# Splitting projected units straight from the bank, and another order of operand transfers

**Profile.** The page is one execution under the profiler, slowest core; times in us unless marked ns, Lnnn a source line. Parts: engine busy times, 40 slices in busy tenths (PEclk is TensorE's granted clock), DMA queues, the critical chain, the costliest instruction groups (busy, mean ns, idle before and its releaser), DMA issues.

```text
span 2107.9 us, 39031 instructions
## 1 busy us (share of the span) xinstructions
PE 1960.6 (93%) x10784; PEld 730.5 (35%) x10784; DVE 1681.9 (80%) x3636; ACT 1308.9 (62%) x2656; POOL 363.4 (17%) x449
## 2 busy tenths in 40 slices
PE   6999669999999999999999999999999999699994
PEld 4555313333333233233323333332333332255552
DVE  6999667989999799789979988987999998243445
ACT  4666306777777677677767776776777777511222
POOL 4666440110000001010000000110000001110112
PEclk9999858999999999999999999999999999899997
DMA  4888994566654545566654454565665410000002
GB/s 163 322 315 277 252 156 59 67 75 74 77 72 61 62 61 68 65 72 75 81 68 61 61 62 61 68 76 65 71 77 70 61 65 15 25 10 20 20 0 80
DMA packets 115880, 184.06 MB, mean 87 GB/s; under 512 B 17248, under 2 KB 85344, under 8 KB 115424
## 3 DMA queue, kind: packets, MB, share of 16 engines
q1 hardware_dynamic: 114960, 179.55, 49.3%
q10 hardware_dynamic: 720, 2.11, 0.3%
HBM read 115.18 MB, written 61.68 MB: 84 GB/s over the span
## 4 chain that ended last, share of the span: by engine, by line
PE 77%; issue 6%; DVE 6%; DMA 3%; POOL 3%; ACT 3%; SPq 1%; DVEq 0%; ACTq 0%; POOLq 0%
PE ps L922 23%; PE ps L901 20%; PE ps L944 17%; PE ps L939 4%; PE ps L1041 4%; PE ps L1050 4%; PE ps L1020 3%; DVE rest L1099 2%; ACT probs L740 1%; POOL self_st L573 1%; DVE mx_c L1220 1%; DMA kc_d<-kc_st 1%; DVE v_st L1112 1%; DMA q_sb<-neg 1%; POOL kc_st L573 1%
## 5 line engine op out<-in xcount | busy, mean ns | idle before, releaser
L740 ACT ACTIVATE probs<-ps 128x512 f32<-128x512 f32 (+4 forms) x2176 | 1040.1, 572 | 416.8 <-PE ps L901 416.8
L1220 DVE TENSOR_REDUCE mx_c<-ps 128x1 f32<-128x512 f32 x1536 | 956.7, 680 | 103.3 <-PE ps L944 99.6
L944 PE MATMUL ps<-kc_sb,cq_sb 96*128 96x512 bf16 x1536 | 543.3, 391 | 0.6 <-DVE mx_c L1220 0.4
L922 PE MATMUL ps<-probs,v_sb 128*17 128x512 f32 (+4 forms) x4352 | 540.7, 569 | 1.3 <-issue 0.2
L901 PE MATMUL ps<-cq_sb,kc_sb 98*128 98x512 bf16 (+1 forms) x1664 | 541.1, 380 | 0.7 <-issue 0.3
L1209 DVE CUSTOM_DVE_ANT_0 ps<-ps,mask_qk 128x128 f32<-128x128 f32 (+3 forms) x512 | 235.9, 518 | 79.6 <-PE ps L939 74.4
L944 PEld LDWEIGHTS ps<-kc_sb,cq_sb 96*128 96x128 bf16 x1536 | 123.8, 97 | 462.2 <-issue 217.5
L599 POOL TENSOR_SCALAR_AFFINE_SELECT probs<-probs 128x512 f32<-128x512 f32 x128 | 81.2, 634 | 881.7 <-ACT probs L740 881.6
L901 PEld LDWEIGHTS ps<-cq_sb,kc_sb 98*128 98x128 bf16 (+1 forms) x1664 | 161.9, 99 | 184.8 <-ACT probs L740 50.4
L901 PE MATMUL ps<-q_sb,k_sb 98*128 98x256 bf16 (+3 forms) x512 | 127.6, 318 | 32.6 <-DMA q_sb<-neg 18.9
L939 PE MATMUL ps<-k_sb,q_sb 96*128 96x128 bf16 (+3 forms) x512 | 138.0, 327 | 14.6 <-DVE mx_s L1209 13.5
(11 more groups left out here) (97 smaller groups left out, 1563.6 us busy)
## 6 DMA issues: line engine op xcount, KB each, us to landing
kc_sb<-kc_d SPq DMA_DIRECT2D x192, 200.1 KB, 8.4
kc_d<-kc_st SPq DMA_DIRECT2D x16, 1200.8 KB, 5.5
v_d<-v_st SPq DMA_DIRECT2D x8, 2312.0 KB, 10.7
v_sb<-v_d SPq DMA_DIRECT2D x32, 578.0 KB, 13.6
k_sb<-k_d SPq DMA_DIRECT2D x192, 64.0 KB, 8.4
q_sb<-q_d SPq DMA_DIRECT2D x192, 64.0 KB, 7.9
cq_sb<-cq_d SPq DMA_DIRECT2D x192, 64.0 KB, 8.9
ctx_in<-in_ctx_t SPq DMA_DIRECT2D x8, 800.5 KB, 13.0
```

The costliest lines, as they stand in the source:

```text
L740: nc.scalar.activation(buf[0:keys, h, lo:T], ps[0:keys, h, lo:T], ACT.Exp, scale=float(1.0 / np.sqrt(D))).then_inc(probs_ready, 1)
L922: mm = nc.tensor.matmul(ps[32 * h:32 * h + DA, ACC_BANK, lo:T], v_sb[g % 2][0:keys, t, h, :], buf[0:keys, h, lo:T], start=first, stop=last ...
L944: mm = nc.tensor.matmul(bank[:, :], cq_sb[ng][0:ROWS, h, qt * P:(qt + 1) * P], kc_sb[ng][0:ROWS, h, c * BANK:(c + 1) * BANK], start=True, ...
L1220: nc.vector.tensor_reduce(out=mx_c[:, c, qt * G + h:qt * G + h + 1], in_=bank[:, :], op=ALU.max, axis=AX.X).then_inc(used, 1)
```

**Timings so far.**

| what | before |
|---|---|
| device time, median of 3 | 2107.07 us (2105.27 to 2109.34) |
| span of the profiled execution | 2107.9 us |
| TensorE / VectorE / ScalarE / GpSimd busy | 93% / 80% / 62% / 17% |
| wait of the chain from 211.57 us for a store of context keys | 22.94 us |
| wait of the chain from 295.81 us for the row of maxima | 21.78 us |
| median time from issue to landing, context-key load | 8.4 us |

**Reference program.**

```python
x = x + _L0_xattn_ref(_layernorm(x, axis=-1), ctx_512, ...)
x = x + _L0_ffn_ref(_layernorm(x, axis=-1), ...)

def _L0_xattn_ref(x, cross_input, Wk, bk, Wq, bq, ...):
    q, k, v = _heads(x @ Wq + bq), _heads(x @ Wk + bk), _heads(x @ Wv + bv)
    y = softmax(causal(q k^T * scale)) @ v
    qc = _heads(x @ Wcq + bcq)
    kc, vc = _heads(cross_input @ Wck + bck), _heads(cross_input @ Wcv + bcv)
    y = y + softmax(qc kc^T * scale) @ vc
    return y @ Wp + bp
```

**Patch.** ScalarE writes the first part from the bank. VectorE takes bank plus bias minus the first part in one instruction, straight from PSUM, and so releases the bank. ScalarE writes the second part as a cast of that rest, one unit later in its order. GpSimd's subtraction stays. The tile `full` goes. A score operand's row d of slot n moves from partition 16n + d to 6d + n, for keys and queries alike. The first step's loads are issued slot by slot between the stores of the batch before the last, and the first row of maxima between the loads of the second and the third step.

```diff
--- before.py
+++ after.py
@@ -117,7 +117,6 @@
             stats = sb(sa, "stats", [P, NQ, 6])
             mv = sb(sa, "mv", [P, NQ, 2])
             lnt = sb(sa, "lnt", [P, 4, NQ])
-            full = [sb(sa, f"full{i}", [P, T]) for i in range(CUT_RING)]
             rest = [sb(sa, f"rest{i}", [P, T]) for i in range(CUT_RING)]
             kc_st = [sb(sa, f"kc_st{i}", [P, PARTS, S], BF16) for i in range(NC)]
             self_st = [sb(sa, f"self_st{i}", [P, PARTS, T], BF16) for i in range(3 * NC)]
@@ -175,7 +174,7 @@
         xt_ready = sem("xt_ready")
         unit_ready = sem("unit_ready")
         unit_evacuated = sem("unit_evacuated")
-        rest_made = sem("rest_made")
+        part1_made = sem("part1_made")
         part2_made = sem("part2_made")
         part3_made = sem("part3_made")
         v_ready = sem("v_ready")
@@ -387,7 +386,7 @@
             def load_ctx(b, half):
                 sp.dma_start(ctx_in[half][:, :], ctx_t[b]).then_inc(ctx_loaded[half], 16)
 
-            def store_a(b, half):
+            def store_a(b, half, between=lambda: None):
                 for place, u in enumerate(UNIT_ORDER):
                     if u < KC_UNITS and u % NCH != NCH - 1:
                         continue
@@ -401,6 +400,7 @@
                         n, m = divmod(u - KC_UNITS, NC)
                         sp.dma_start(self_d[n][:, bass.ds(b * C + m * P, P), :].rearrange("q r t -> r q t"),
                                      self_st[n * NC + m][:, :, :]).then_inc(self_stored[n * NC + m], 16)
+                    between()
 
                 sp.wait_ge(v_evacuated, b * V_UNITS + V_UNITS + 2)
                 sp.dma_start(v_d[bass.ds(b * HG, HG)].rearrange("g p n -> p g n"),
@@ -422,12 +422,13 @@
 
                     load_ctx(b + 2, half)
 
-            def load_qk(s, slot):
+            def load_qk(s, slot, slots=range(SLOTS)):
                 r0 = s * GR
-                for n in range(SLOTS):
+                for n in slots:
                     for dst, src, part in ((kc_sb, kc_d, K_PART[n]), (k_sb, self_d[1], K_PART[n]),
                                            (q_sb, self_d[0], Q_PART[n]), (cq_sb, self_d[2], Q_PART[n])):
-                        sp.dma_start(dst[slot][n * D:(n + 1) * D, :, :],
+
+                        sp.dma_start(dst[slot][n:ROWS:SLOTS, :, :],
                                      src[part, bass.ds(r0, GR), :].rearrange("(h d) t -> d h t", d=D)
                                      ).then_inc(qk_loaded[slot], 16)
 
@@ -478,15 +479,22 @@
 
             for stored in kc_stored + self_stored:
                 sp.wait_ge(stored, 32)
-            load_qk(0, 0)
+
+            slots = iter(range(SLOTS))
+
+            def load_next_slot():
+                for n in slots:
+                    load_qk(0, 0, [n])
+                    break
+
+            store_a(B - 2, 0, load_next_slot)
             sp.wait_ge(v_stored[0], 32)
             load_v(0, 0)
-            for half in range(2):
-                store_a(B - 2 + half, half)
+            store_a(B - 1, 1)
             wait_phase_a(sp)
-            for s in range(1, HG - 1):
-                load_qk(s, s)
+            load_qk(1, 1)
             max_rows(0, 0, unit_of(-1, 0, SMAX_T))
+            load_qk(2, 2)
             batch_b(0, True, False)
             with sp.Fori(1, B - 1) as b:
                 batch_b(b, False, False)
@@ -660,7 +668,6 @@
 
         @block.scalar
         def _(act):
-            act.sem_inc(unit_evacuated, UNIT_RING)
             act.sem_inc(gates_read, GATES)
             act.dma_start(wctx[:, :, :], w_ctx).then_inc(wctx_loaded, 16)
             act.dma_start(cols[:, :], b_cols).then_inc(wctx_loaded, 16)
@@ -682,11 +689,22 @@
                     act.wait_ge(t_ready, b * NC + k + 1)
                     nc.scalar.activation(xt[:, k, :], ps[:, k, :], ACT.Copy).then_inc(xt_ready, 1)
 
+            def second(b, half, place):
+                u = UNIT_ORDER[place]
+                if u < KC_UNITS:
+                    c0, w = CHUNKS[u % NCH]
+                    st = kc_st[u // NCH][:, :, c0:c0 + w]
+                else:
+                    w = T
+                    st = self_st[u - KC_UNITS][:, :, :]
+                act.wait_ge(unit_evacuated, b * UNITS + place + 1 + UNIT_RING)
+                nc.scalar.activation(st[:, 1, :], rest[(half * UNITS + place) % CUT_RING][:, 0:w],
+                                     ACT.Copy).then_inc(part2_made, 1)
+
             def batch_a(i, half, last):
                 b = i * 2 + half
                 for place, u in enumerate(UNIT_ORDER):
                     n = b * UNITS + place
-                    at = (half * UNITS + place) % CUT_RING
                     bank = 2 + (half * UNITS + place) % UNIT_RING
                     if place == XHAT_AT and not last:
                         normalise_x(b + 1, 1 - half)
@@ -706,9 +724,11 @@
                         act.wait_ge(self_stored[which * NC + m], b * 16 + 16)
                     act.wait_ge(unit_ready, n + 1)
 
-                    act.wait_ge(rest_made, n + 1)
-                    nc.scalar.activation(full[at][:, 0:w], ps[:, bank, 0:w], ACT.Identity, bias=bias)
-                    nc.scalar.activation(first, ps[:, bank, 0:w], ACT.Identity, bias=bias).then_inc(unit_evacuated, 1)
+                    nc.scalar.activation(first, ps[:, bank, 0:w], ACT.Identity, bias=bias).then_inc(part1_made, 1)
+
+                    if place:
+                        second(b, half, place - 1)
+                second(b, half, UNITS - 1)
                 if not last:
 
                     act.wait_ge(v_ready, (b + 1) * V_UNITS)
@@ -1077,7 +1097,7 @@
 
         @block.vector
         def _(dve):
-            dve.sem_inc(rest_made, CUT_RING)
+            dve.sem_inc(unit_evacuated, UNIT_RING)
             dve.sem_inc(v_evacuated, 2)
 
             for k in (kc_sb[0], k_sb[0]):
@@ -1087,19 +1107,22 @@
 
                 n = b * UNITS + place
                 at = (half * UNITS + place) % CUT_RING
+                bank = 2 + (half * UNITS + place) % UNIT_RING
                 if u < KC_UNITS:
-                    c0, w = CHUNKS[u % NCH]
-                    st = kc_st[u // NCH][:, :, c0:c0 + w]
+                    m, (c0, w) = u // NCH, CHUNKS[u % NCH]
+                    col = COL_CK + m
+                    first = kc_st[m][:, 0, c0:c0 + w]
                 else:
+                    which, m = divmod(u - KC_UNITS, NC)
                     w = T
-                    st = self_st[u - KC_UNITS][:, :, :]
-                dve.wait_ge(unit_evacuated, n + 1 + UNIT_RING)
+                    col = (COL_Q, COL_K, COL_CQ)[which] + m
+                    first = self_st[u - KC_UNITS][:, 0, :]
+                dve.wait_ge(part1_made, n + 1)
 
                 dve.wait_ge(part3_made, n + 1)
-                nc.vector.tensor_tensor(out=rest[at][:, 0:w], in0=full[at][:, 0:w], in1=st[:, 0, :],
-                                        op=ALU.subtract).then_inc(rest_made, 1)
-                dve.wait_ge(rest_made, n + 1 + CUT_RING)
-                nc.vector.tensor_copy(st[:, 1, :], rest[at][:, 0:w]).then_inc(part2_made, 1)
+                ins = nc.vector.scalar_tensor_tensor(out=rest[at][:, 0:w], in0=ps[:, bank, 0:w], scalar=cols[:, col:col + 1],
+                                               in1=first, op0=ALU.add, op1=ALU.subtract)
+                ins.then_inc(unit_evacuated, 1)
 
             def values(b, i, half, j):
                 bank = 6 + (half * V_UNITS + j) % 2
```

**After the run.** Faster: a run takes 2.3% less time than it did.

The changed kernel takes 2058.32 us (median of 4 runs, 2056.01 to 2060.49) against 2106.61 us before (median of 4): a ratio of 0.9767, 95% interval 0.9753 to 0.9781, or 48.3 us less. The forecast was 2061 us, in a range of 2042 to 2080. The span of the profiled execution is 2058.7 us.

A forecast was written before the change was run, and what follows sets the result against it. With VectorE relieved of its cast, the transfers were to pace the projections, at 25.5 us a batch. Savings of 14 + 13 + 19 = 46 us gave a forecast of 2061 us, range 2042 to 2080 us.

The forecast's parts named there:

- VectorE paced the projections, and taking its cast away relieves them: Projection phase: VectorE, busy 37.66 of 40 us, sets the 27.8 us batch; without the cast it needs about 16 us.
- The forecast's price for the cast: Projection phase: the cast taken off VectorE costs 0.74 us a unit, 10.3 us a batch of 14 units.
- The pace then passes to the transfers, at 25.5 us a batch: Projection phase: transfers, busy 0.90 of the time, set the pace; 25.0 us at full share, counted as 25.5.
- The term: Projection phase: 2.3 us less in each of six batches, 14 us in all.
- The last two batches fall from 69.9 to 57 us: End of projections: loads dealt between stores and spread over more partitions, their own bytes included, give 13 us less.
- The wait of 18.9 us for the row of maxima goes with the order of transfers: Hand-over to attention: with only one step's loads ahead of the row, the first scores' wait goes, 19 us.
- Spreading a load over partitions makes it faster: Last two projection batches: spreading loads over more partitions was named beside dealing them between stores, within the 57 us expected.
- Other partitions change nothing inside the attention: Attention phase: the loads are not what is waited for, so other partitions change nothing there.
- The forecast's rival, interleaved rows that load more slowly: Attention: slower loads bring rows of maxima 2 us late in 32 steps, costing 64 us, near 2125 us; slower chance 0.03.
- The three terms: Six projection batches 14 us, last two batches 13 us, hand-over to attention 19 us: 46 us less.

**Why the prediction was right, but for the engine that paces the projections.**

The main cause of the gain is that the score operands' loads became fast. Each transfer wrote 16 neighbouring partitions; interleaved, it writes every sixth partition of 96. A load of context keys then lands in 3.1 us instead of 8.4. That line alone made the kernel 24.4 us faster, half of the 48.3; taken out of the changed kernel, it cost 20.5 to 22.3 us, by the runs that it is compared with. The order of transfers alone was worth 15.8 us, the split on VectorE and ScalarE alone 10.9 us.

**VectorE paced the projections, and taking its cast away relieves them: right.** With half of the contraction of six units a batch left out of the kernel before, TensorE lost work and a batch stayed at 27.77 us. The split alone brought it to 25.80. The forecast's price for the cast, 10.3 us a batch, held: VectorE's busy time fell from 26.3 to 16.1 us a batch. But nearly half of that price was waiting for GpSimd and not casting: of the 69.9 us of 95 casts, 32.6 are what 41 of them took beyond the 0.37 or 0.43 us of an undisturbed one, 4.8 us a batch.

**The pace then passes to the transfers, at 25.5 us a batch: this step failed.** It passed to TensorE. The chain of waits through a batch of the changed kernel holds TensorE alone, and one batch of its instructions back to back is 25.6 us. With the same half of the contraction left out of the changed kernel a batch fell to 22.4 us, and the transfers moved 377 GB/s against the 330 or so of the changed kernel: they were not at their limit. The number, 25.5 against 25.80, was near by chance. The forecast had set TensorE's 39 busy us of 40 aside as inflated by waits; of the 27.77 us of a batch only about 2 were not back-to-back work. And it took the busy share of the transfers, 0.90, as a scale whose full mark is the limit. The term measured 10.5 us up to the sixth batch's store, against the forecast 14.

**The last two batches fall from 69.9 to 57 us: right in direction, mis-sized.** They took 50.2 us. The forecast charged for the loads' own bytes, again as if the transfers were the limit. TensorE was busy without a gap from 181.95 to 228 us, nearly to the end of both: its turning of rows starts at 171.91 and 197.66 us, 25.75 us apart. No part alone reached this: 59.2 us with the interleaved rows alone, 61.0 with the order alone, 69.4 with the split alone, and 59.2 with split and order; the other two pairs were not run. In the kernel before, the slow loads and the stores share one queue, so a store issued behind them lands late, and ScalarE waits for it before it may write the staging tile again. The chain of the kernel before shows it (start us, us, what):

```profile
...
211.57 22.94 DMA kc_d<-kc_st
235.03 0.60 ACT kc_st L711
...
```

With the interleaved rows alone that store's wait is 8.77 us; with the order alone another store of context keys still holds the chain for 16.63.

**The wait of 18.9 us for the row of maxima goes with the order of transfers: right for that wait, incomplete for the path.** In the changed kernel the first scores wait for nothing, and the hand-over, the stretch from the last store of values to the first cross scores, is 17.1 us shorter, against 19. But with the order alone an idle time of 11.08 us appeared before the cross scores, whose row of maxima now stood behind the third step's loads. Only with the fast loads beside the order are both waits gone. Alone, the interleaved rows shortened the hand-over by 13.8 us, the order by 9.8. What is left of it in the changed kernel is mostly two other pieces of the chain of waits, the landing of the last value store and VectorE's search for the maxima:

```profile
...
232.16 11.55 DMA v_d<-v_st
...
245.19 24.02 DVE mx_c L1243 x40
...
```

**Spreading a load over partitions makes it faster: the forecast used this only in passing.** The trace of the kernel before already showed what mattered. While two steps' operands were loaded, the transfer engines were busy all of the time at 107 GB/s, yet in the projections they moved 322 GB/s at a share of 0.90. With the same bytes sent to every sixth partition, and nothing else changed, the share fell to 0.53 at 152 GB/s: the 16 neighbouring partitions they were written to had held these loads up. The Trainium skill's page "SBUF — State Buffer", section "Door 1: The DMA port swizzle (why `[64,N]` ≈ `[32,N]`)", says that DMA bandwidth goes by how many of 16 ports the partitions reach, and gives partitions 0 to 15 four ports and about 109 GB/s. The trace agrees, with 107 GB/s. By that page's formula a slot's interleaved partitions reach 13 or 14 ports, an estimate; no run here counts ports.

**Other partitions change nothing inside the attention: right.** From the first cross scores to the end the kernel before takes 1779.0 us, and 1779.0 with the interleaved rows alone (1777.1 with the whole change), while from 320 to 1640 us the transfer engines' share falls from 0.55 to 0.24. The forecast's rival, interleaved rows that load more slowly, did not come about.

The three terms measured 10.5 + 19.7 + 17.1 = 47.3 us, of the 49.2 by which the spans of the two profiled executions differ, against 14 + 13 + 19 = 46. The near total is luck: errors of opposite sign, 3.5 and 1.9 us too much and 6.7 too little, nearly cancelled.

**What to carry to other kernels.**

Read a transfer's busy share together with its GB/s: here engines that were busy all the time at a third of the rate seen elsewhere in the trace pointed to where the data landed, and a stride over partitions, which left TensorE's work as it was (25.81 against 25.92 us while two steps were loaded), was worth more than a reordering (24.4 against 15.8 us). When an engine is relieved, find the next pace by adding up the shortest back-to-back durations of each engine's instructions in one batch, not from busy shares, which hold waits for TensorE and are no scale of capacity for transfers. After moving one transfer forward in a queue, look at the next small transfer that now stands behind the load.

**What the runs showed of the hardware that was not expected.**

A transfer to every sixth partition is slower to issue: SyncE's queue spent 0.59 us on one instead of 0.43, and 24 loads took 15.3 us to issue instead of 11.3, although a load of context keys landed in 3.1 us instead of 8.4.

GpSimd's subtraction held up VectorE's cast from SBUF to SBUF. In the kernel before, the cast of 400 columns took longer (897 ns on average) than that of 512 (525 ns). The timelines of GpSimd and VectorE in the kernel before:

```profile
...
149.77 1.48 POOL L573 TENSOR_TENSOR self_st<-rest,self_st 128x512 bf16<-128x512 f32 x1
...
153.54 1.75 POOL L573 TENSOR_TENSOR self_st<-rest,self_st 128x512 bf16<-128x512 f32 x1 [1.09 <-DVE self_st L1102]
...
```

```profile
...
150.27 1.21 DVE L1102 CAST kc_st<-rest 128x401 bf16<-128x401 f32 x1
...
154.31 1.21 DVE L1102 CAST kc_st<-rest 128x400 bf16<-128x400 f32 x1
...
```

Both casts start inside a subtraction and end 0.23 us after it (151.48 behind 151.25, 155.52 behind 155.29). So it is throughout: the 34 casts of 400 or 401 columns that start inside one take 1.20 or 1.21 us and end 0.22 to 0.24 us after it, and the other 20 take 0.37. The Trainium skill's page "SBUF — State Buffer", section "SBUF: two separate sides", calls the port pair that VectorE and GpSimd share an exclusive lock, held for a whole instruction. The trace agrees for the casts, with the 0.23 us.

The same subtraction takes 1156 ns on average after the change instead of 1440, and not for want of the casts, which came behind it. Before, it took 1.15 or 1.16 us where VectorE's own subtraction from SBUF did not overlap it, and 1.41 to 1.75 where that one was running at its start or began 0.17 us later. In the changed kernel VectorE's subtraction takes one of its operands from the bank, and GpSimd's takes 1.15 or 1.16 us whether the two overlap or not.
